# Packing the last two edge groups to one row per node before the scatter, with 48 and 36 weight columns and sooner gathers

**Profile.** One profiled execution on the slowest core, in us unless ns is written; L12 is line 12 of the kernel. 1 busy time (PEld: TensorE's weight loads), 2 busy tenths in 40 slices (PEclk: granted clock), 3 DMA queues, 4 the chain that ended last, 5 costly groups with the idle time before them and its releaser, 6 DMA issues. The chain is left out here.

```text
span 876.5 us, 7934 instructions
## 1 busy us (share of the span) xinstructions
PE 562.2 (64%) x1992; PEld 323.9 (37%) x1992; DVE 580.3 (66%) x1694; ACT 286.5 (33%) x505; POOL 622.5 (71%) x673
## 2 busy tenths in 40 slices
PE   0255555546767876676994367875787877878641
PEld 0123222224444544443441233433545545544310
DVE  2799999993111011058893499895279999999983
ACT  0122122211111111112100125665256766766652
POOL 6577777777777776775777576653777777777773
PEclk9975555556665565556997589998889999999975
DMA  1344444434121211234500255643379999999962
GB/s 47 103 134 142 167 135 170 139 129 136 51 54 51 55 52 48 51 98 163 212 2 2 48 144 165 186 140 131 127 252 360 413 366 398 376 373 383 371 209 98
DMA packets 47983, 146.36 MB, mean 167 GB/s; under 512 B 17375, under 2 KB 25288, under 8 KB 47929
## 3 DMA queue, kind: packets, MB, share of 16 engines
q1 hardware_dynamic: 21992, 67.84, 22.6%
q10 hardware_dynamic: 7632, 47.71, 13.8%
q0 software_dynamic: 18304, 30.22, 12.4%
HBM read 84.73 MB, written 64.87 MB: 171 GB/s over the span
## 5 line engine op out<-in xcount | busy, mean ns | idle before, releaser
L607 POOL DMA_INDIRECT z_d<-big,out_i x196 | 192.5, 982 | 69.9 <-issue 58.3
L509 POOL DMA_INDIRECT rows<-in_x,src_i x189 | 191.5, 1013 | 68.8 <-issue 57.0
L509 POOL DMA_INDIRECT rows<-in_x,pair_i x126 | 119.0, 944 | 42.3 <-issue 42.3
L1481 PE MATMUL ps<-ident,rows 128*128 128x128 f32 x322 | 69.5, 382 | 99.7 <-DMA rows<-in_x,src_i 60.2
L1481 PEld LDWEIGHTS ps<-ident,rows 128*128 128x128 f32 x322 | 54.6, 198 | 141.1 <-DMA rows<-in_x,src_i 69.0
L736 ACT ACTIVATE room<-room,lnsm 128x128 f32<-128x128 f32 x208 | 82.4, 480 | 2.2 <-DVE lnsm L1450 2.2
L1442 DVE TENSOR_TENSOR room<-room,ps 128x512 f32<-128x512 f32 (+1 forms) x92 | 51.3, 614 | 31.3 <-PE ps L1747 31.3
L1288 DVE SCALAR_TENSOR_TENSOR ringB<-ps,bkc,zring 128x896 f32<-128x896 f32 x12 | 13.8, 1150 | 84.2 <-PE ps L1477 84.2
L1476 PE MATMUL ps<-ringA,wm 128*128 128x512 f32 x56 | 53.3, 1052 | 25.1 <-ACT ringA L620 22.6
L569 POOL DMA_INDIRECT alpha_d<-gs,back_i x54 | 52.7, 975 | 23.5 <-issue 23.5
L1747 PE MATMUL ps<-rows,ident 128*128 128x512 f32 (+1 forms) x114 | 58.1, 599 | 15.7 <-DMA rows<-z_d 15.7
(11 more groups left out here) (327 smaller groups left out, 1105.4 us busy)
## 6 DMA issues: line engine op xcount, KB each, us to landing
z_d<-zring ACTq DMA_DIRECT2D x24, 896.0 KB, 3.7
room<-in_x SPq DMA_DIRECT2D x22, 896.0 KB, 8.0
y<-room ACTq DMA_DIRECT2D x22, 896.0 KB, 8.1
rows<-z_d SPq DMA_DIRECT2D x14, 896.0 KB, 9.0
ringB<-z_d SPq DMA_DIRECT2D x7, 896.0 KB, 9.1
zring<-z_d SPq DMA_DIRECT2D x6, 896.0 KB, 12.4
room<-last_d SPq DMA_DIRECT2D x21, 224.0 KB, 3.5
zring<-in_x SPq DMA_DIRECT2D x5, 896.0 KB, 6.5
```

The costliest lines, as they stand in the source:

```text
L509: pool.indirect_dma_start(out=rows[:, slot, k * D:(k + 1) * D], out_offset=None, in_=x[:, :], in_offset=column(table, t + k)).then_inc(don ...
L607: pool.indirect_dma_start(out=z_d[:, :], out_offset=column(out_i, (GROUPS - 1 - s) * U + k), in_=group(big, GROUPS - 1 - s)[:, k * D:(k + ...
L1481: last = pe.transpose(out[:, k * P:(k + 1) * P], data[:, k * P:(k + 1) * P], ident[:, :])
```

**Old kernel.**

- median of 3 runs: 880.83 us (880.41 to 881.34)
- profiled execution: 878.27 us, span 876.5 us
- PE, PEld busy: 562.2 us (64%), 323.9 us (37%)
- DVE busy: 580.3 us (66%)
- ACT busy: 286.5 us (33%)
- POOL busy: 622.5 us (71%)
- granted TensorE clock, mean: 0.758

**Computes.**

```python
x_i = x[dst]; x_j = x[src]
key   = (x_i @ Wk + bk).reshape(-1, H, DH)
msg   = (x_j @ Wm + bm).reshape(-1, H, DH)
query = (x_j @ Wq + bq).reshape(-1, H, DH) / sqrt(DH)
scores = sum(query * key, axis=2)
alpha  = softmax of scores over the edges of one src, times their count
out = segment_sum((msg * alpha[:, :, None]).reshape(-1, D), dst, N)
h = out @ W1 + b1
h = (h - mean(h, 0)) * rsqrt(var(h, 0) + 1e-5) * gamma + beta
y = layernorm(x + relu(h) @ W2 + b2)
```

**Change tried.** The source list is loaded on ScalarE's queue, turned by TensorE before VectorE has looked at the order of the destinations, and `indexed`, which starts the message gathers, is given as soon as that order is known. The marks of runs, the destination and output indices and the count of late edges are made between steps of the second sort. GpSimd scatters 48 weight columns instead of 54, and 36 instead of 30 are laid by products. For groups 0 and 1 a rank of each run's last row is made after the sort; in dense turns 2 to 11 VectorE makes 20 one-hot matrices of 128x128 from it, TensorE packs the rows of group 0 to 128 and of group 1 to 256, with their node indices, ScalarE keeps them, and GpSimd scatters 1 and 2 tiles instead of 7 and 7. Where a group holds more runs than that, `late` is raised. Two of the first three subtractions of the last stage come ahead of the preparation of the rest row.

```diff
-SENT = 27
+SENT = 24
+DENSE_SLOTS = {0: 1, 1: 2}
+PICKS = [(g, c, k) for g in DENSE_SLOTS for c in range(DENSE_SLOTS[g]) for k in range(c, U)]
...
+            load_list(sp, 0, dst, dst_in)
...
+            load_list(act, SORT, src, src_in)
+            act.wait_ge(src_in, 48)
+            act.activation(pay, raw[:, SORT:2 * SORT], ACT.Identity).then_inc(pay_made, 1)
...
+            dve.wait_ge(turned, 1)
+            index(src_i, 1, N - 1.0)
             dve.wait_ge(order_dve, 2)
...
             with dve.Else():
+                dve.sem_inc(sorted_keys, 1)
+                dve.sem_inc(indexed, 1)
...
+            v = sort(va, vb, 2, (same_before, same_behind, count_late, keep_late))
...
             dve.sem_inc(tables, 1)
+            step(dve.memset(sc[:, :], 0.0))
+            for q in range(1, 3):
+                step(dve.tensor_copy(sel[32 * q:32 * q + 32, :], sel[0:32, :]))
+
+            dve.wait_ge(row_in, 16 * len(DENSE_SLOTS))
+            step(dve.tensor_copy(run_row, last_row))
+            step(dve.tensor_scalar(node_at, out_i[:, 0:2 * U], -2.0 * SKIP, None, ALU.add))
+            step.settle()
+            step(dve.tensor_tensor_scan(rank_row, ones[0:33, 0:1].to_broadcast([33, GW]), run_row, 0.0,
+                                        ALU.mult, ALU.add))
+            step.settle()
+            step(dve.tensor_tensor(key_row, rank_row, run_row, ALU.mult))
+            step.settle()
+            step(dve.tensor_scalar(key_row, key_row, -1.0, None, ALU.add))
...
+            dve.sem_inc(ranked, 1)
...
+            dve.wait_ge(keys_turned, 1)
...
+            dve.sem_inc(keys_kept, 1)
             many = dve.value_load(many_i[0:1, 0:1], min_val=0, max_val=2)
...
-            first_edges(0)
+            for j in range(len(first_z)):
+                first_edges(j)
...
                     bn_rows(s, 0, n)
+                for i in range(2 * s - 4, 2 * s - 2):
+                    if 0 <= i < len(PICKS):
+                        dve.tensor_scalar(pick[i], cols[:, 0:P], key_of(*PICKS[i]), None,
+                                          ALU.is_equal).then_inc(pick_made, 1)
...
             pe.wait_ge(mx_kept, EARLY)
             pe.wait_ge(m_kept, EARLY)
+            pe.wait_ge(ranked, 1)
+            for k in range(U):
+                last = pe.transpose(PS[2][:, 64 * k:64 * k + 33], key_row[:, k * P:(k + 1) * P], ident[0:33, 0:33])
+            last.then_inc(keys_turned, 1)
+            pe.wait_ge(keys_kept, 1)
             many = pe.value_load(many_i[0:1, 0:1], min_val=0, max_val=2)
...
+            def pack_dense(g):
+                p = (GROUPS - 1 - g) % 2
+                pe.wait_ge(pick_made, len(PICKS))
+                pe.wait_ge(z_kept, GROUPS - 1 - g)
+                for i, (o, c, k) in enumerate(PICKS):
+                    if o == g:
+                        pe.matmul(PS[p][:, 512 + c:513 + c], pick[i], node_at[:, g * U + k:g * U + k + 1],
+                                  start=k == c, stop=k == U - 1)
+                        last = pe.matmul(PS[p][:, c * P:(c + 1) * P], pick[i], group(big, g)[:, k * D:(k + 1) * D],
+                                         start=k == c, stop=k == U - 1)
+                last.then_inc(dense_made, 1)
...
+            def keep_dense(g):
+                n = DENSE_SLOTS[g] * P
+                act.wait_ge(dense_made, len(DENSE_SLOTS) - g)
+                out = PS[(GROUPS - 1 - g) % 2]
+                act.activation(picked_i[:, g:g + DENSE_SLOTS[g]], out[:, 512:512 + DENSE_SLOTS[g]], ACT.Identity,
+                               bias=skipped)
+                act.activation(group(big, g)[:, 0:n], out[:, 0:n], ACT.Identity).then_inc(z_dense, 1)
...
+            def scatter(s, together):
+                g = GROUPS - 1 - s
+                few = together and g in DENSE_SLOTS
+                if few:
+                    pool.wait_ge(z_dense, len(DENSE_SLOTS) - g)
...
+                for k in range(sent(s, together)):
```

More of the change, by code:

```diff
@@ L29 @@
 LP = E // SORT
+LIST = 96
 CN = 14
@@ L59, with sent, sent_to @@
 FIRST = [0, 1, 4]
+DENSE_SLOTS = {0: 1, 1: 2}
+PICKS = [(g, c, k) for g in DENSE_SLOTS for c in range(DENSE_SLOTS[g]) for k in range(c, U)]
 def after(k):
     return k - min(k // 3, 4) + (2 if k == DENSE_TURNS - 2 else 3 if k == DENSE_TURNS - 1 else 0)
+def sent(s, together):
+    return DENSE_SLOTS.get(GROUPS - 1 - s, U) if together else U
+def sent_to(s, together):
+    return 16 * sum(sent(b, together) for b in range(s % 4, s + 1, 4))
 def pieces(k):
@@ L195, in build, with span, key_of @@
         score = gs[:, 2 * PT * H:4 * PT * H].rearrange("p (a h t) -> p a h t", a=2, h=H)
+        def span(t, g):
+            return t[:, g * GW:(g + 1) * GW]
+        run_row, rank_row, key_row = (span(big, GROUPS - 1)[0:33, :], ringB[0:33, 0, :], ringB[0:33, 1, :])
+        last_row = zring[:, 2, 0:GW // 2].bitcast(BF16)[0:33, :]
+        node_at, skipped = picked[:, 3 * U:5 * U], picked[:, 5 * U:5 * U + 1]
+        pick = ([sc[:, i * P:(i + 1) * P] for i in range(7)] + [gs[:, i * P:(i + 1) * P] for i in range(6)]
+                + [t[:, :] for t in (wk, wq, wm, w1, down, up)] + [cols[:, P:2 * P]])
+        assert len(pick) >= len(PICKS)
+        def key_of(g, c, k):
+            j = (g + c) * U + k
+            return picked[:, j:j + 1]
         PS = [ctx.enter_context(nc.psum_tensor(f"ps{i}", [P, 1024], F32)) for i in range(4)]
@@ L214, in build @@
         late_pe, late_dve, late_ready = sem("late_pe"), sem("late_dve"), sem("late_ready")
+        late_kept, row_clear, row_in, ranked, keys_turned, keys_kept = (
+            sem(n) for n in ("late_kept", "row_clear", "row_in", "ranked", "keys_turned", "keys_kept"))
+        pick_made, dense_made, z_dense = sem("pick_made"), sem("dense_made"), sem("z_dense")
         zero_made = sem("zero_made")
@@ L383, in load_flags @@
                              same_d[g * GW:g * GW + GW + 1].partition_broadcast(P)).then_inc(f_in[g % 4], 16)
+            sp.wait_ge(row_clear, 1)
+            for g in DENSE_SLOTS:
+                sp.dma_start(last_row[32 * g:32 * g + 1, :],
+                             last_d[g * GW:(g + 1) * GW].rearrange("(o n) -> o n", o=1)).then_inc(row_in, 16)
             load_flags(0)
@@ L425, in _, with load_z @@
             sp.wait_ge(late_ready, 1)
-            late = sp.value_load(late_i[0:1, 0:1], min_val=0, max_val=ROWS)
-            def load_z(s, last):
+            late = sp.value_load(late_i[0:1, 0:1], min_val=0, max_val=ROWS + 2)
+            def load_z(s, last, together):
                 for b in range(max(0, last - 3), last + 1):
-                    sp.wait_ge(e_out[b % 4], (b // 4 + 1) * 16 * U)
+                    sp.wait_ge(e_out[b % 4], sent_to(b, together))
                 if s >= 4:
@@ L436, in work @@
                 for s in range(DENSE_TURNS):
-                    load_z(s, after(s) if together else GROUPS - 1)
+                    load_z(s, after(s) if together else GROUPS - 1, together)
                     if 5 <= s + 1 < DENSE_TURNS:
                         load_x(s + 1)
+                for s in range(GROUPS - 4, GROUPS):
+                    sp.wait_ge(e_out[s % 4], sent_to(s, together))
             with sp.If(late > 0):
-                for h in range(4):
-                    sp.wait_ge(e_out[h], 16 * U * (GROUPS // 4))
+                for s in range(GROUPS - 4, GROUPS):
+                    sp.wait_ge(e_out[s % 4], sent_to(s, False))
                 work(False)
@@ L491, in _ @@
             step(pool.iota(col_i[:, :], [[1, SORT]], base=0, channel_multiplier=0))
-            step(pool.memset(sel[:, :], 1.0))
+            own = sel[0:32, :]
+            step(pool.memset(own, 1.0))
             step.settle()
[L494 to L501, removed]
+            step(pool.affine_select(out=own, in_=own, compare_op=ALU.is_ge, fill=0.0, base=0,
+                                    pattern=[[1, GW]], channel_multiplier=-DH))
+            step.settle()
+            step(pool.affine_select(out=own, in_=own, compare_op=ALU.is_ge, fill=0.0, base=DH - 1,
+                                    pattern=[[-1, GW]], channel_multiplier=DH))
+            step.settle()
             pool.sem_inc(consts2, 1)
@@ L574, in _ @@
             pool.sem_inc(a_all, 1)
+            late = pool.value_load(late_i[0:1, 0:1], min_val=0, max_val=ROWS + 2)
             for n in range(1, 4):
@@ L598, in _ @@
             pool.wait_ge(zeroed, 16 * CHUNKS)
-            for s in range(GROUPS):
-                if s:
+            def scatter(s, together):
[3 more added lines that the diff above has]
+                    pool.wait_ge(z_dense, len(DENSE_SLOTS) - g)
+                elif s:
                     pool.wait_ge(z_kept, s)
@@ L603, in _ @@
                     pool.wait_ge(e_out[s % 4], (s // 4) * 16 * U)
-                for k in range(U):
+                for k in range(sent(s, together)):
                     if s == 0 and k in FIRST:
                         pool.wait_ge(z_first, FIRST.index(k) + 1)
```

(169 more changed lines are left out.)

57 lines of the change are left out of this document (29 added, 28 removed).

**Estimate beforehand.** GpSimd's indirect DMAs were taken to set the pace nearly throughout, with VectorE equally full in the last stage. Terms of -5.3, +5.5, -7.7, -4.0 and -2.5 summed to -14, so 867 us, within 859 to 874.

**After the run.** Run time went down by 2.4%.

| | before | after |
|---|---|---|
| median | 880.62 us (877.47 to 881.34, 4 runs) | 858.80 us (856.23 to 861.11, 4 runs) |
| ratio | | 0.9758, 95% interval 0.9718 to 0.9799 |
| profiled execution, its span | 878.27 us, 876.5 us | 856.23 us, 854.4 us |
| PE, DVE busy | 562.2, 580.3 us | 580.9, 598.1 us |
| POOL busy, instructions | 622.5 us, 673 | 603.5 us, 652 |

What follows compares the result with a forecast made beforehand.

Steps and rivals of the forecast that it cites:

- GpSimd sets the pace until the last stage: Nearly throughout, GpSimd's indirect DMAs set the pace, busy 71% of the span; in the last stage VectorE is equally full.
- Start: Before the pair gathers: source list turned beforehand and VectorE shedding waits in its sort bring the tables 5.3 us sooner.
- Given back: Between tables and first flip of pair rows: ranking delays the flip 6.5 us, stalling GpSimd's third pair block 5.5 us.
- Weights: Weight scatters on GpSimd: six fewer at 1.28 us each save 7.7 us; VectorE and TensorE place six columns more.
- Tail: Last stage: VectorE's waits of 8.2 and 1.2 us go, one-hot products cost 5.4; 4.0 us gained, perhaps 2.5 more.

**Why the prediction was right in direction and too small.**

The main cause of the 21.8 us, two thirds of them by medians, is that GpSimd's gathers start sooner and that it scatters six weight columns fewer. Each was put back alone: with the lists, the release of the gathers and the marks put back the kernel took 866.2 us against 858.8, and with 54 instead of 48 weight columns scattered 866.1 us. The packing, from which the change has its name, is worth the least by medians: without it 863.9 us. By medians the three are worth 7.4, 7.3 and 5.1 us, 19.8 in all; 4.5 us of the start's earlier first pair gather were in none of them. By ratios they are 5.5, 6.5 and 3.1, and the last is not clear of noise.

- **GpSimd sets the pace until the last stage.** Right for the start and the weights: putting them back cost GpSimd 8.1 and 7.7 us, and 7.4 and 7.3 came out in the time. For the stall it is not shown (below).
- **Start, forecast 5.3 us sooner at the tables.** This is the step that failed. The first pair gather came 12.6 us sooner (206.06 to 193.48). The estimate counted only the waits for marks that VectorE shed. It left out that VectorE, in the kernel before, waited 6.44 us for the source list before it read the destinations at 12.94 us; with two queues, and no wait for the whole clearing, it read them at 6.42. With the loading alone put back it read them at 12.64 and the first pair gather moved 5.5 us. Of the other 7.1 us, the marks and the release of the gathers made 2.6 when they were put back as well (198.98 to 201.57); 4.5 stayed with all of that undone. The idle time and its releaser stood in the timeline ahead of the prediction, and no term of the sum prices them.
- **Given back, forecast a GpSimd stall of 5.5 us.** Right as a stall, and not shown as a term of the time. From the first pair gather to the third block it took 17.54 us before and 23.17 after, 5.6 more. With the packing and its ranking out it was 17.66; with the ranking moved behind the counts 19.75. So 3.4 us are a matter of place: the ranking stands in front of the flip that frees the buffer, and VectorE idles for long stretches right behind it. The other 2.2 are TensorE's message products at the lower of its two clock levels: 6.07 us at a granted clock of 0.50 with the ranking moved, 3.88 at 0.98 without the packing. But without the packing the first z_d scatter came 3.4 us later than with it (594.62 and 591.22 us), and the kernel took 5.1 us longer, about what the last stretch alone lost (4.9), as if the stall had cost nothing. Either what follows took up the stall, or these single executions differ by their clocks; this stays open.
- **Weights, forecast 7.7 us.** Right: 67.83 to 60.08 us, and 67.77 with the columns put back. The six columns moved to products cost nothing, as they ended with the scatters. There is little more to be had this way: TensorE's products took until 470.2 us, and the last scatter was issued at 468.46.
- **Tail, forecast 4.0 and 2.5 us.** From the 21st z_d scatter to the end 4.6 us were gained; the first 21 lost 0.9. Of VectorE's final waits of 8.2, 1.2 and 1.2 us none was left, 10.6 in all. The one-hot products cost less than the 5.4 forecast: a turn with two of them took 8.35 us in the mean and one without 8.13, so ten such turns cost 2.2. But three new waits in one turn took 3.7 us (2.22, 1.05 and 0.39 at 815 to 818), and these the sum had at nothing: TensorE's products for packing group 1 stand ahead of that turn's own, and took 9.0 us, most of them at a granted clock of 0.50. With the ranking moved they took 5.8 us at 1.00, none of the three waits was there, and the last stretch was 4.1 us shorter (230.88 us); in three more kernels that pack, the clock fell and the waits came to 3.5 to 3.8 us. At the start of the stage, the second z_d group came only 17.6 us sooner, where the first had come 18.4 sooner: GpSimd waited 2.08 us for it, by the order of the program because the row that its products need is now prepared after the three subtractions. Without the packing the last stretch was 239.9 us, as before.
- **Not forecast: 3.1 us in the softmax stretch.** The change does not touch its work. It took 53.3 us before and 50.2 after, and 53.0, 51.7, 51.7, 53.6 and 53.2 with parts of the change undone or moved, at granted clocks of 0.56 to 0.70, lowest in the slowest and highest in the fastest, but not in order between (53.2 us at 0.66). It may be part of why the profiled execution is 2.6 us under the median.

Against the two profiled executions the sum was 8.1 us short, and the start's 7.3 are nearly all of it. Against the runs with a part undone the shortfall is spread: the sum gave the packing 1.0 us net of its stall (4.0 and 2.5 less 5.5), and without it the kernel took 5.1 us longer. The two accounts differ by what the stall is worth in the time, which no run settles.

What stays open: in three kernels (without the packing, with the ranking moved, with the list loading put back) the stretch after the weights took 30.9 us at granted clocks of 0.78 and 0.79; in the other four it took 28.6 to 29.1 at 0.88. The last of the three has the whole stall, so the stall is not the cause. Each is one execution, and it was not tried further.

**What to carry to other kernels.**

Price every idle time ahead of the first instruction of a chain by its releaser: here an engine waited 6.4 us for a list that it needed only later, and putting that wait back alone moved the pair gathers by 5.5 us. When new preparation is put between a table and the first step that frees a buffer, the engine that waits for the buffer stalls for it, here 5.6 us; a few steps later part of it fell into idle time (3.4 us). Whether such a stall reaches the end has to be measured: here taking it away did not shorten the kernel. Where two engines are level, taking 14 us from one yields only the other's remaining waits, here 10.6 us less what the change adds: 2.2 of VectorE's own work, and 3.7 of waits for new work on a third engine that stands ahead of the old.

**What the runs showed of the hardware.**

VectorE stood still for 4.06 us between reading a value that decides a branch (9.40 us) and its next operation behind the skipped branch (13.60), though nothing was awaited; a skip of another branch after the sort cost 1.38 us. The profile shows both as idle time that no other engine ends. The Trainium skill, in "Advanced Engine Details and Errata", section Control Flow Timing, gives about 108 ns for a compare and branch. Both gaps here hold the loading of the value as well, and the parts were not measured apart; a sum has to go by the measured gap, which is far above.

GpSimd's indirect DMAs of 128 rows took 0.94 to 1.01 us each in the mean with 0.30 us between them, whether gathers, weight scatters or z_d scatters. The Trainium skill, in "Perfetto Trace Analysis", section DMA Instruction — SWDGE (GPSIMD), says that such a slice ends with the last descriptor written and not with the data; the trace agrees in that scatters of every kind follow one another at this rate with no wait for the earlier one to land.

TensorE's granted clock decided small stretches of the same work. The products that pack group 1 took 9.00 us at a mean of 0.64 in the changed kernel and 5.80 at 1.00 with the ranking moved. In the first they began at 1.00, after TensorE had waited 1.24 us for ScalarE, and from 806.35 us to their end the clock was 0.50, the lower of the two levels (1.2 of 2.4 GHz), though TensorE was busy without a break. The softmax stretch took 50.2 us at a mean of 0.70 and 53.6 at 0.56, a mixture of the two levels in both.
